# Order of score products and values products in the softmax attention stage of a two-layer attention and expert kernel

**Profiler page.** How to read it: one execution, slowest core, us unless ns; L and a number is a source line. 1 busy time by engine, 2 the same in 40 slices (tenths; PEclk the granted TensorE clock), 3 DMA queues, 4 the chain that set the end, 5 groups by cost and what they waited for, 6 DMA issues and landing times. The chain is left out here.

```text
span 1597.9 us, 33826 instructions
## 1 busy us (share of the span) xinstructions
PE 1315.1 (82%) x8964; PEld 1068.9 (67%) x8995; DVE 756.8 (47%) x2640; ACT 646.3 (40%) x1973; POOL 625.3 (39%) x836
## 2 busy tenths in 40 slices
PE   6888888842999999999999949877761299999967
PEld 2444444432999999999999926655551188888755
DVE  5557777650333333333333346755442055555558
ACT  5777777721222222222222214444453133333345
POOL 3335666661111111111111101155667455555568
PEclk9999999955999999999999979989975599999989
DMA  4222333226777777777777463344223445455478
GB/s 121 73 74 86 101 103 95 89 86 185 246 226 237 221 224 234 224 220 239 223 221 238 137 214 114 94 124 127 83 77 119 126 151 156 154 159 153 135 271 281
DMA packets 203958, 257.27 MB, mean 161 GB/s; under 512 B 108560, under 2 KB 172176, under 8 KB 194128
## 3 DMA queue, kind: packets, MB, share of 16 engines
q1 hardware_dynamic: 182608, 200.06, 41.6%
q0 software_dynamic: 19488, 53.34, 9.2%
q10 hardware_dynamic: 1680, 1.71, 0.5%
HBM read 197.50 MB, written 63.56 MB: 163 GB/s over the span
## 5 line engine op out<-in xcount | busy, mean ns | idle before, releaser
L789 POOL DMA_INDIRECT y_dram<-e_y,e_index x71 | 69.4, 977 | 452.0 <-DVE e_y L834 438.7
L876 PE MATMUL e_y_ps<-down_sb,e_hidden 128*128 x852 | 195.5, 379 | 0.0
L811 ACT ACTIVATE e_gate<-e_gate_ps,e_w_gu 128x128 f32<-128x128 f32 x284 | 81.2, 368 | 265.5 <-PE e_gate_ps L867 258.3
L1370 POOL DMA_INDIRECT y_dram<-e_y,e_index x143 | 138.3, 967 | 122.6 <-DVE e_index L1399 113.4
L867 PE MATMUL e_gate_ps<-e_rows_t,e_w_gu 128*128 128x128 f32 x1136 | 139.9, 277 | 39.3 <-DVE e_rows_t L839 39.3
L827 DVE SCALAR_TENSOR_TENSOR e_hidden<-e_up_ps,e_w_gu,e_gate 128x128 f32<-128x128 f32 x284 | 79.9, 344 | 192.2 <-PE e_up_ps L867 192.2
L876 PEld LDWEIGHTS e_y_ps<-down_sb,e_hidden 128*128 128x128 f32 x852 | 156.4, 190 | 18.4
L867 PEld LDWEIGHTS e_gate_ps<-e_rows_t,e_w_gu 128*128 128x128 f32 x1136 | 139.3, 194 | 42.9 <-issue 39.4
L1016 POOL DMA_INDIRECT rows_dram<-l_copies,l_slot_i x128 | 126.9, 991 | 82.3 <-issue 45.4
L1444 PE MATMUL e_gu_ps<-gate_up_sb,e_rows_t 128*128 x572 | 155.6, 395 | 1.0 <-issue 0.4
L332 ACT ACTIVATE probs_sb<-s_ps,row_neg_sb 128x128 f32<-128x128 f32 x512 | 149.8, 408 | 3.3 <-DVE row_neg_sb L409 3.2
(11 more groups left out here) (197 smaller groups left out, 2397.8 us busy)
## 6 DMA issues: line engine op xcount, KB each, us to landing
e_w_gu<-gate_up SPq DMA_DIRECT2D x71, 1393.5 KB, 6.3
e_rows<-rows_dram SPq DMA_DIRECT2D x143, 128.5 KB, 2.1
c_y_in<-y_dram SPq DMA_DIRECT2D x32, 512.0 KB, 5.2
e_rows<-rows_dram SPq DMA_DIRECT2D x560, 16.0 KB
l_y_in<-y_dram SPq DMA_DIRECT2D x32, 256.0 KB
down_sb<-down SPq DMA_DIRECT2D x32, 192.0 KB
x_in_sb<-x SPq DMA_DIRECT2D x32, 128.0 KB
ctx_t_sb<-ctx_t SPq DMA_DIRECT2D x32, 128.0 KB, 2.2
```

The source lines that it names most:

```text
L789: pool.indirect_dma_start(out=D.y0, out_offset=at_rows(index[:, t % RB, :]), in_=y[:, t % YB, :], in_offset=None).then_inc(y_out[t % YB], 16)
L811: last = act.activation(gate[:, t % 2, c, :], gate_ps[:, c, :], ACT.Silu, bias=bias(t, c, slice(0, P)))
L876: last = pe.matmul(y_ps[t % 2][:, :], hidden[:, t % 2, c, :], W.down[:, bass.ds(e, 1), c, :].squeeze(1), start=(c == 0), stop=(c == NCH - 1))
L1370: pool.indirect_dma_start(out=D.y1, out_offset=at_rows(index[:, t % IB, :]), in_=y[:, t % YB, :], in_offset=None).then_inc(y_out[t % YB], 16)
```

**Timings so far.**

- median of 3 runs: 1591.48 us (1591.03 to 1602.88)
- the profiled execution's own time, span: 1599.91 us, 1597.9 us
- PE, PEld busy: 1315.1 us (82%), 1068.9 us (67%)
- DVE, ACT, POOL busy: 756.8 us (47%), 646.3 us (40%), 625.3 us (39%)
- softmax stage, 15 to 330 us: PE, ACT, DVE, POOL busy: 264.01, 238.59, 202.05, 155.72 us

**Reference program.**

```python
# x, ctx: (32, 128, 256); 16 heads of 16
def _L0_xattn_ref(Q, K, V):
    scores = jnp.einsum('bhqd,bhkd->bhqk', q, k) * scale
    scores = jnp.where(causal_mask, scores, jnp.finfo(scores.dtype).min)
    attn = jax.nn.softmax(scores, axis=-1)
    out = jnp.einsum('bhqk,bhkd->bhqd', attn, v)
...
x = x + _L0_xattn_ref(_layernorm(x), ctx_1024, ctx_1024)
x = x + _L0_ffn_ref(_layernorm(x), ...)    # 8 experts, the 2 farthest
x = x + _L1_xattn_ref(_layernorm(x), ctx_1024, ctx_1024, ...)
x = x + _L1_ffn_ref(_layernorm(x), ...)    # 16 experts, top 4
```

**Change tried.** On TensorE, in each turn, the first half of the next batch's scores is issued before the first group's values products of this batch, where it was issued after them. The other engines' programs stay as they were.

```diff
                 turn_probs(t, 1)
             if 0 <= t + 2 < B + 9:
                 turn_rows(t + 2)
+            if 0 <= t + 1 < B:
+                scores(t + 1, 0)
             if 0 <= t < B:
                 values(t, 0)
-            if 0 <= t + 1 < B:
-                scores(t + 1, 0)
             if 0 <= t - 1 < B:
                 turn_output(t - 1)
             if 0 <= t < B:
```

**Outcome.** Change in run time: -0.77%.

The kernel takes 1585.2 us (median of 8 runs, 1578.02 to 1587.33) against 1597.47 us for the kernel before in runs of the same sitting (median of 8, 1591.03 to 1602.88). The ratio is 0.9923, with a 95% interval of 0.9896 to 0.9949: about 12 us, or 0.8%, faster. The profiled span fell from 1597.9 to 1583.5 us.

The account below looks back on a forecast made before the run. It took ScalarE and TensorE handing work to each other as the bound, with copy_qx limiting the gain to 0.29 us a batch. 0.29 x 31 = 9 us, so 1591.5 - 9 = 1582.5 us, range 1576 to 1590.

Parts of the forecast that it names:

- Main cause: TensorE, softmax stage: first values products wait 0.94 us for copy_o, 31 times, 30.8 us in all; scores fill this gap.
- Why not the full 0.94 us: TensorE, third group's turning: waits for copy_qx until 168.52 us, can begin at 168.66 instead of 168.95; gain 0.29 us a batch.
- The sum: Softmax loop: 0.29 us a batch x 31 = 9 us, so 1591.5 - 9 = 1582.5 us.
- The way to a slower kernel: GpSimd or VectorE holds the loop; next stage loses a tenth of 70 us: about 1598 us. Slower by over 1%: 0.03.

**Why the prediction of 1582.5 us came out close, and which term was mis-sized.**

The forecast was about 9 us less and within 1%; measured were about 12 us less (ratio 0.9923). That 1582.5 us lies only 2.7 us from the measured 1585.2 is in part luck. It was counted from 1591.5 us, the median of three runs of the kernel before, whose median over eight is 1597.47: a base 6.0 us too low and a gain 3.3 us too small partly cancelled.

**Main cause: right.** The change takes off TensorE a wait of 0.94 us a turn for copy_o, the eviction of the previous batch's output (30.8 us in all, now 1.1 us), because the score products that don't need it go first. That this wait is the cause was shown by removing it in another way: with TensorE's order as before and copy_o one place earlier on ScalarE, the kernel took 1585.27 us against 1585.2 with the change, and its late turns 9.39 us, the same.

**Why not the full 0.94 us: right.** The prediction said that the next step, turning the third group's probabilities, would wait for copy_qx on ScalarE, which frees the PSUM bank they share, and that a turn would gain 0.29 us. 24 late turns fell from 9.67 to 9.39 us, 0.28 each. TensorE now waits 0.40 us for copy_qx in each turn (forecast: about 0.5). Moving copy_qx ahead of the fourth group's exponentials on ScalarE, in the changed kernel, brought a further 15 us, to 1570.14 us; the same move in the old order left the turns at 9.67 us.

**The sum: a term was mis-sized.** The gain was put at 0.29 us in each of 31 turns, read from one late turn. It came in 30, as in the last turn no next scores exist and a wait of 1.1 us for copy_o stays, and in the early ones it was larger. In the early turns copy_qx evicts half the columns, since no rows of the routing step are there yet. It takes 0.51 us instead of 0.72, so the cut-off comes 0.21 us sooner and the gain is 0.5 us: turns at the full clock fell from 9.1 to 8.6 us. The rows of an early turn before the change say the same: copy_qx ended at 41.71 + 0.51 = 42.22 us, the turning began at 42.86, and with the hand-over of 0.14 us it could have begun 0.50 us sooner. By the Trainium skill's page "ScalarE: Activation LUTs", section "What ACT_TABLE_LOAD costs", an activation takes 0.833 ns for each column beside a fixed part; an estimate from this figure is 0.21 us for 256 columns. The trace agrees: 0.72 - 0.51 = 0.21 us. Early after the change:

```profile
74.29 0.51 ACT L351 ACTIVATE qx_t_sb<-t_ps 128x256 f32<-128x256 f32 x1
```

**A term was missing: TensorE's clock.** In the kernel before, three of six early turns took 10.7 us instead of 9.1. The clock had been granted at 0.50 after the wait of about 1.16 us, and the score products took up to 2.08 us for 1.13. In the profiled execution that is about 3 x 1.6 = 4.8 us, and with the change, which leaves no such wait there, no turn is long. With the order as before and the wait filled by useless transposes the clock stayed at 1.00, the long turns went, all others kept their length, and the kernel took 1594.19 us against 1599.22 (ratio 0.9975, 0.9959 to 0.9992). Of the six profiled executions the four without the full wait have no fall in their early turns, and the two with it have three and two. What the falls cost the median is less sure: the second of those two, with only copy_qx moved in the old order, had a median of 1594.6 us, as low as with the transposes. The Trainium skill's page "TensorE: Matmul & The Clock Gate", section "A second HAM failure mode: psum-queue depth-cycling", tells of short idles between groups of matmuls that make the clock swing between its two levels. This trace agrees in the early turns, while from 90 to 300 us, with waits of 0.94 us a turn, the clock stayed at 1.00.

In numbers: late turns 24 x 0.28 = 6.7 us, early turns 6 x 0.49 = 2.9 us, clock 4.8 us, less 0.4 us at the ends of the stage, make within rounding the 14.1 us by which the last copy_qx came sooner in the profiled executions. The median moved by 12.3 us. Other executions of the kernel before may have had fewer long turns; that is not shown, since only one was profiled, and the changed kernel's own runs spread over 9 us.

**The way to a slower kernel** was that GpSimd or VectorE would hold the turn and the next stage lose to a low clock. Neither came: a turn of 8.82 us was reached with copy_qx moved, so both had room at 9.39, and from the last copy_qx to the end it is 1254.0 us against 1254.3.

**What to carry to other kernels.**

When work is moved into a wait, the gain is not the wait's length but the distance to the next thing that the engine has to wait for: find the end of the last input of the step after the gap (here copy_qx, 0.43 us before its user started) and add the hand-over. Do this for each kind of turn, since here the first turns carried less work and gained 0.49 us where the late ones gained 0.28. This pair of engines could be untied on either side, by the order of the one or of the other (1585.2 and 1585.27 us), and the second wait, once it had come to bind, was worth more than the first (15 us against 12).

**What the runs showed of the hardware that was not expected.**

In the kernel before, a wait of 1.15 to 1.16 us on TensorE, once in each early turn of 9.1 us, was followed in three of six turns by a granted clock of 0.50 for some 3 us, and each of these turns was 1.6 us longer; in the other three it was not. With 0.6 us of useless transposes put into the wait, so that 0.72 us of it was left, the profiled execution has the clock at 1.00 from 20 to 90 us and none of the long turns, and the whole kernel was 4 us faster by the ratio and 5 us by the medians.
